# Half of the low parts of a split matrix made by an accumulating DMA instead of VectorE

### What is the reference?

```python
def _cxin_conv(x, a, eps, W, b):
    ax = a @ x
    h = ax + (1.0 + eps[0]) * ax
    for i in range(3):
        h = relu(h @ W[i].T + b[i])
    return h
out1 = _cxin_conv(x, adj, eps1, W1, b1)
out2 = _cxin_conv(x2, adj, eps2, W2, b2)
merged = concatenate((out1, out2), axis=1) @ Wm.T + bm
return layernorm(x + merged, eps=1e-5)
```

### What does the change do?

In the odd groups of chunks 1 to 7 VectorE makes no subtraction. ScalarE writes the rounded value to `a_hi` as before, and then the rounded value times -1 to `a_lo` in a second pass; GpSimd then issues a DMA that reads the raw group from HBM again and adds it to `a_lo` in SBUF. TensorE waits for that transfer in odd groups, and for `a_hi` and `a_lo` group by group where it had waited once for a pair. The load buffer of an odd group is free after the negated pass. The loads of chunk 1 are written out ahead of the loop, and GpSimd, which also issues the stores of the output, does so between the adds.

```diff
--- before.py
+++ after.py
@@ -55,6 +40,8 @@
 NORM_STEP = 13
 EARLY = (4, 2, 0)
 WARM = 8
+ADDED = 4
+VLOW = GROUPS // 2
 
 TAIL = ([(0, 0, None), (0, 1, None), (0, 2, None), (1, 0, None), (0, 3, None)]
         + [(1, n, half) for n in range(1, STAGES) for half in range(2)])
@@ -148,6 +135,8 @@
         first_lo_ready = sem("first_lo_ready")
         a_hi_ready = sem("a_hi_ready")
         a_lo_ready = sem("a_lo_ready")
+        a_neg_ready = sem("a_neg_ready")
+        lo_added = [sem(f"lo_added{k}") for k in range(ADDED)]
         x_hi_ready = sem("x_hi_ready")
         x_lo_ready = sem("x_lo_ready")
         w_hi_ready = sem("w_hi_ready")
@@ -195,11 +184,13 @@
         def _(sp):
             def load_group(c, g):
 
-                if isinstance(c, int) and c == 0:
-                    if g >= LOADS:
-                        sp.wait_ge(a_lo_ready, g - LOADS + 1)
-                else:
-                    sp.wait_ge(a_lo_ready, c * GROUPS + (g - LOADS + 1))
+                if isinstance(c, int) and (c == 0 or (c == 1 and g < LOADS)):
+                    if c * GROUPS + g >= LOADS:
+                        sp.wait_ge(a_lo_ready, c * GROUPS + g - LOADS + 1)
+                elif g % 2 == 0:
+                    sp.wait_ge(a_lo_ready, GROUPS + (c - 1) * VLOW + (g - LOADS) // 2 + 1)
+                else:
+                    sp.wait_ge(a_neg_ready, (c - 1) * VLOW + (g - LOADS) // 2 + 1)
                 sp.dma_start(a_in[:, g % LOADS, :],
                              adj_rows[bass.ds((c * GROUPS + g) * P, P), :]).then_inc(a_loaded[g % LOADS], 16)
 
@@ -224,7 +215,9 @@
                     load_x(g // XPG, 1)
                 if g == 12:
                     sp.dma_start(w_in[:, :, :], wts).then_inc(w_loaded, 16)
-            with sp.Fori(1, CHUNKS) as c:
+            for g in range(GROUPS):
+                load_group(1, g)
+            with sp.Fori(2, CHUNKS) as c:
                 for g in range(GROUPS):
                     load_group(c, g)
 
@@ -258,11 +251,22 @@
             nc.gpsimd.tensor_tensor(w_lo[:, :, :], w_in[:, :, :], w_hi[:, :, :].bitcast(F32),
                                     ALU.subtract).then_inc(w_lo_ready, 1)
             pool.sem_inc(normed_free, 1)
-            with pool.Fori(0, LAST) as m:
-                pool.wait_ge(norm_ready, (m + 1) * TILES)
-                pool.dma_start(out_chunks[:, bass.ds(m, 1), :], normed[:, :]).then_inc(stored, 16)
-                pool.wait_ge(stored, (m + 1) * 16)
-                pool.sem_inc(normed_free, 1)
+
+            def add_rows(c, g):
+                pool.wait_ge(a_neg_ready, (c - 1) * VLOW + g // 2 + 1)
+                pool.dma_start(a_lo[:, g % RING, :], adj_rows[(c * GROUPS + g) * P:(c * GROUPS + g + 1) * P, :],
+                               accum_op=ALU.add).then_inc(lo_added[g // 2 % ADDED], 16)
+
+            for c in range(1, CHUNKS):
+                for g in range(1, GROUPS, 2):
+                    add_rows(c, g)
+                    if c > 1 and g == 7:
+                        pool.wait_ge(stored, (c - 1) * 16)
+                        pool.sem_inc(normed_free, 1)
+                pool.wait_ge(norm_ready, c * TILES)
+                pool.dma_start(out_chunks[:, c - 1, :], normed[:, :]).then_inc(stored, 16)
+            pool.wait_ge(stored, LAST * 16)
+            pool.sem_inc(normed_free, 1)
 
 
         @block.tensor
@@ -275,8 +279,13 @@
                     if g % XPG == 0:
                         pe.wait_ge(x_lo_ready, 2 * (g // XPG) + b + 1)
                 else:
-                    if b == 0 and g % 2 == 0:
-                        pe.wait_ge(a_lo_ready, c * GROUPS + g + 2)
+                    if b == 0:
+                        pe.wait_ge(a_hi_ready, c * GROUPS + g + 1)
+                        if g % 2 == 0:
+                            pe.wait_ge(a_lo_ready, GROUPS + (c - 1) * VLOW + g // 2 + 1)
+                        else:
+                            pe.wait_ge(lo_added[g // 2 % ADDED],
+                                       (c - 1) * (16 * VLOW // ADDED) + 16 * (g // 2 // ADDED + 1))
                     if g == 0:
                         pe.wait_ge(h_ready[b], (c - 1) * STAGES + 1)
                 s = g % RING
@@ -459,6 +468,8 @@
                 if not (isinstance(c, int) and c == 0) or g >= RING:
                     act.wait_ge(group_used, c * GROUPS + (g - RING + 1))
                 nc.scalar.copy(a_hi[:, s, :], a_in[:, g % LOADS, :]).then_inc(a_hi_ready, 1)
+                if not (isinstance(c, int) and c == 0) and g % 2:
+                    nc.scalar.mul(a_lo[:, s, :], a_in[:, g % LOADS, :], -1.0).then_inc(a_neg_ready, 1)
 
             def take_acc(b, m):
                 if b == 0:
@@ -552,6 +563,8 @@
                         dve.wait_ge(hi, g + 1)
                         nc.vector.tensor_tensor(a_lo[:, s, cols], a_in[:, g, cols], a_hi[:, s, cols].bitcast(F32),
                                                 ALU.subtract).then_inc(ready, 1)
+                    return
+                if not (isinstance(c, int) and c == 0) and g % 2:
                     return
                 dve.wait_ge(a_hi_ready, c * GROUPS + g + 1)
                 nc.vector.tensor_tensor(a_lo[:, s, :], a_in[:, g % LOADS, :], a_hi[:, s, :].bitcast(F32),
```

### What did one profiled run look like?

The page is one execution under the profiler, slowest core; times in us unless marked ns, Lnnn a source line. Parts: engine busy times, 40 slices in busy tenths (PEclk is TensorE's granted clock), DMA queues, the critical chain, the costliest instruction groups (busy, mean ns, idle before and its releaser), DMA issues.

```text
span 420.8 us, 5224 instructions
## 1 busy us (share of the span) xinstructions
PE 410.4 (98%) x1807; PEld 337.3 (80%) x1807; DVE 262.2 (62%) x419; ACT 203.1 (48%) x244; POOL 13.5 (3%) x23
## 2 busy tenths in 40 slices
PE   6999999999999999999999999999999999999994
PEld 3788888888888888888888888888888888888884
DVE  2998666548663686628666296645866368564265
ACT  3886454346543563445444464435644455443032
POOL 3103000000000000000000000000000000000000
PEclk9699999999999999999999999999999999999996
DMA  6998854418643385434844266441964248540000
GB/s 215 364 398 337 289 197 137 162 52 285 197 159 131 109 289 180 153 109 170 293 143 150 100 222 252 150 150 61 312 199 150 100 134 309 165 158 8 2 26 25
DMA packets 22441, 74.06 MB, mean 176 GB/s; under 512 B 2656, under 2 KB 2912, under 8 KB 22432
## 3 DMA queue, kind: packets, MB, share of 16 engines
q1 hardware_dynamic: 21744, 72.10, 49.8%
q0 software_dynamic: 688, 1.84, 1.4%
HBM read 71.83 MB, written 2.10 MB: 176 GB/s over the span
## 4 chain that ended last, share of the span: by engine, by line
PE 96%; DMA 2%; DVE 1%; SPq 0%; ACT 0%; issue 0%; DVEq 0%
PE acc L292 28%; PE acc L293 28%; PE acc L296 28%; PE mlp L308 3%; PE mlp L309 2%; PE mlp L312 2%; DMA x_in<-x 2%; PE merged L309 1%; PE merged L308 1%; PE merged L312 1%; PE turned L335 1%; DVE normed L626 0%; SPq L217 0%; DVE x_lo L543 0%; PE acc L324 0%; ACT x_hi L448 0%
## 5 line engine op out<-in xcount | busy, mean ns | idle before, releaser
L292 PE MATMUL acc<-a_hi,x_hi 128*128 128x512 f32 x512 | 202.0, 395 | 3.3 <-DVE x_lo L543 3.0
L293 PE MATMUL acc<-a_hi,x_lo 128*128 128x512 f32 x512 | 200.7, 392 | 0.0
L296 PE MATMUL acc<-a_lo,x_hi 128*128 128x512 f32 x512 | 200.5, 392 | 0.0
L557 DVE TENSOR_TENSOR a_lo<-a_in,a_hi 128x1024 fp32r<-128x1024 f32 x124 | 151.4, 1232 | 53.0 <-ACT a_hi L461 51.6
L461 ACT CAST a_hi<-a_in 128x1024 fp32r<-128x1024 f32 x124 | 127.8, 1046 | 29.6 <-DMA a_in<-adj_t 28.1
L292 PEld LDWEIGHTS acc<-a_hi,x_hi 128*128 128x128 f32 x512 | 96.9, 189 | 25.2 <-DVE x_lo L543 4.3
L296 PEld LDWEIGHTS acc<-a_lo,x_hi 128*128 128x128 f32 x512 | 96.8, 189 | 21.3 <-DVE a_lo L553 0.6
L293 PEld LDWEIGHTS acc<-a_hi,x_lo 128*128 128x128 f32 x512 | 97.0, 189 | 20.2
L477 ACT ACTIVATE h<-mlp,bias_sb 128x512 f32<-128x512 f32 x45 | 30.9, 687 | 91.6 <-PE mlp L312 91.6
L562 DVE CAST h_hi<-h 128x512 fp32r<-128x512 f32 x60 | 25.6, 427 | 68.0 <-ACT h L477 57.9
L566 DVE TENSOR_TENSOR h_lo<-h,h_hi 128x512 fp32r<-128x512 f32 x60 | 41.5, 692 | 2.0
(11 more groups left out here) (110 smaller groups left out, 160.5 us busy)
## 6 DMA issues: line engine op xcount, KB each, us to landing
a_in<-adj_t SPq DMA_DIRECT2D x124, 512.0 KB, 4.0
x_sb<-x SPq DMA_DIRECT2D x8, 256.0 KB, 5.7
a_in<-adj_t SPq DMA_DIRECT2D x8, 256.0 KB, 7.4
x_in<-x SPq DMA_DIRECT2D x8, 256.0 KB, 6.3
out<-normed POOLq DMA_DIRECT2D x7, 256.0 KB, 3.9
w_in<-wts SPq DMA_DIRECT2D x1, 512.0 KB, 6.9
out<-normed SPq DMA_DIRECT2D x2, 128.0 KB, 1.8
bias_sb<-bias POOLq DMA_DIRECT2D x1, 3.0 KB, 3.9
```

What stands on the lines that cost most here:

```text
L292: nc.tensor.matmul(acc[b][:, :], xh, ah, start=(t == 0), stop=False)
L293: nc.tensor.matmul(acc[b][:, :], xl, ah, start=False, stop=False)
L296: last = nc.tensor.matmul(acc[b][:, :], xh, al, start=False, stop=(t == T - 1))
L557: nc.vector.tensor_tensor(a_lo[:, s, :], a_in[:, g % LOADS, :], a_hi[:, s, :].bitcast(F32), ALU.subtract).then_inc(a_lo_ready, 1)
```

### What were the times without the change?

| | |
|---|---|
| median of 3 runs | 418.97 us (418.45 to 421.47) |
| span of the profiled execution | 420.8 us |
| TensorE (PE) busy | 410.4 us, 98% |
| VectorE (DVE) busy | 262.2 us, 62% |
| ScalarE (ACT) busy | 203.1 us, 48% |
| GpSimd (POOL) busy | 13.5 us, 3% |
| moved by DMA | 74.06 MB, 176 GB/s over the span |

### What did the forecast say?

TensorE was taken to bound the kernel, with nothing gained from VectorE; stalls of likely 0.35 us at group 13 in each of 7 chunks, 2.5 us in all, gave 421.5 us, range 418.3 to 435.

### What happened to the run time?

Run time went up by 5.2%.

The changed kernel takes 443.04 us (median of 4 runs, 438.74 to 445.73) against 419.49 us before, 23.5 us more. A run that lies more than 1.5% above the fastest of its kernel is left out of the ratios: here that is the one of 445.73 us, which is also the profiled one (span 443.1 us), and further down one of 439.51 us. The ratio is 1.0517 with a 95% interval of 1.0452 to 1.0582, which is 21.7 us (19.0 to 24.4).

The account below looks back on a forecast made before the run.

Parts of the forecast that it names:

- the bound: TensorE, 96% of the chain of waits; 56 subtractions off VectorE bring nothing, 56 more ScalarE passes cost nothing by themselves.
- the tightest place: Group 13: GpSimd may issue at 137.45 us, TensorE reaches the group at 143.6, leaving 6.15 us.
- A chunk was put at 49.2 us: Chunk length against which the queues' time was set: 24.4 us of adds, counted twice, beside 24.4 of loads.
- the stall at group 13: TensorE's wait for the late adding transfer: 0 to 1.3 us, likely 0.35, in each of 7 chunks, 2.5 us.
- 6.1 alone, 6.1 to 7.5 beside the load: Estimated landing in us of the adding transfer, by itself or beside the load that the same signal releases.
- The two cases that the forecast named: The adding transfer landing alone, 6.1 us, or beside the load released by the same signal, 6.1 to 7.5 us.
- The extra 1.5 us for the second reading: The adding transfer also reads its target: 0.5 MB more at 344 GB/s, 1.5 us on its landing.
- The sum: A stall of 0 to 1.3 us, likely 0.35, in each of 7 chunks: 2.5 us, giving 421.5 us.
- the other places have time enough: Groups 1 and 3 have about 8 us from issue to need, the others 9 to 11.
- the rival that the prediction named: At the chunk boundary transfers queue and land in 8 or 9 us, giving 435 us; no chance of its own.

### Why was the prediction wrong?

The forecast was 421.5 us with a range of 418.3 to 435; the kernel takes 443.04. Both places where the loss arises were named; what a late add costs was set too low.

**The main cause.** The DMA that adds into SBUF lands in about 8 us, and TensorE does not have that long at two places of each chunk: group 13, and groups 1 and 3 at the start of the next chunk. With plain copies of the same size in place of the adds, the transfers landed in 4.6 us and the kernel took 420.94 us, the time of before. With the 35 adds kept that have the time, and groups 1, 3 and 13 on VectorE, it took 421.09. In the changed kernel's profile the stalls are 15.4 us of recorded idle time in 8 waits, plus about 0.15 us each between the modelled end of a matmul and the next start; and the granted clock was 0.53 to 0.61 in the 3.5 us behind four of them, where the matmuls fall behind their pace by about 1.6 us each, 6.4 in all. 15.4 + 1.2 + 6.4 = 23.0 us; the spans of the profiled executions differ by 443.1 - 420.8 = 22.3, and the medians by 23.5. The clock part is that of the profiled execution, which had the lowest mean clock of the four runs (0.975; the others 0.976 to 0.990).

**Right: the bound and the tightest place.** The forecast said that TensorE bounds the kernel, that less work on VectorE brings nothing and that more on ScalarE costs nothing by itself. All three held: with the copies, VectorE was 63.0 us less busy than before and ScalarE 51.2 us more, and the time stayed. Group 13 was named as the tightest place, with 6.15 us from issue to need; it was the tightest, with 5.6 in chunk 2 and 4.2 in the last chunk. A chunk was put at 49.2 us, and the stores of the kernel before come every 49.7.

**Mis-sized: the stall at group 13.** The step that failed first is the stall of "0 to 1.3 us, likely 0.35" in each chunk, the landing of the add less the time that TensorE has. It was 1.0 to 2.7 us. The time at hand was 0.5 us shorter than forecast in chunk 2, and the landing, given as "6.1 alone, 6.1 to 7.5 beside the load", was 8.2 at group 13 of chunk 2 (5.3 to 8.3 over the chunks). The two cases that the forecast named were not far off: with only group 13's add in the kernel, it landed in 6.8 to 7.5 us beside the loads, and in 5.4 in the last chunk, where none are left. But that alone gave stalls of 1.2 to 1.9 us and 434.75 us for the kernel, since the landing lay at the upper end and not at 6.5, and the time at hand was shorter. The adds of the groups around it, which brought the landing to 8.2, had no term.

The extra 1.5 us for the second reading was nearly right as occupancy. With the 5.9 us of the old GpSimd transfers (1.4% of 420.8) taken off, 37.6% of 443.1 us is 2.87 us of all 16 engines for one add; the copy takes 1.50 by the same sum, and the load 1.52, so the add costs 1.9 times a copy. At group 15, with the shortest landings, the add took 5.1 to 5.5 us and the copy 3.5 to 3.8, about 1.7 more, which is what 1.37 us of occupancy and 0.33 of GpSimd's longer issue (0.86 against 0.53 us) add up to. Beside the loads at group 13 the difference to the copy was 2.6 us (7.0 against 4.4) and with all adds 3.8. So the part beyond 1.7 us comes with the other transfers; how they hold each other up inside the queues no run shows.

The Trainium skill (Collectives: The Full Stack, "The bandwidth ceiling: the fold count and why AG ≠ RS ≠ AR") says of a reduce-scatter between cores that it runs at half the rate of a gather since its add needs two source reads, not since the addition takes time. The 1.9 times of this case agrees in size; no run here shows the reads themselves. The Trainium skill's page on plain transfers (DMA: Bandwidth & Descriptors, "Anatomy of one DMA — SWDGE (gpsimd) path") gives about 2.0 us plus the bytes at 436 GB/s, by which 512 KB is an estimated 3.2 us; the copies measured 3.5 at the least and 4.6 in the median, and the measurement decides.

**Left out: what a stall does to the clock.** The sum had the idle time of a stall and nothing behind it. Of the seven stalls at group 13, the three shorter ones (1.0, 1.5 and 2.4 us) kept the granted clock at 1.00 in the following 3.5 us; the four of 2.5 to 2.7 us were followed by matmuls of 0.43 us. With group 13 started earlier, a stall of 2.1 us in the last chunk was followed by them too, so the length alone does not decide. With the stall filled by ten dummy matmuls the pace stayed at 0.23 us; from store to store a chunk took 52.2 us with them, 54.1 without, and 49.7 before the change. The fillers cost 16.0 us themselves, and the whole time, 439.88 us against 443.04, is no proof of a gain, as the intervals overlap. By the Trainium skill (TensorE: Matmul & The Clock Gate, "What's actually happening") the throttled clock is the default state and activity releases it; the trace agrees, as the clock came back to 0.99 under running matmuls and never fell where the stall was filled.

**Wrong in its verdict: the other places have time enough.** Groups 1 and 3 were given "about 8" us and passed as covered. At the start of a chunk ScalarE catches up, its loads follow at once, the adds come on top, and the DMA share is 1.0. With group 13 back on VectorE, adds landed there in 9.2 and 10.1 us and loads in 9.8, and TensorE was ready 7.8 us after the issue. This is the rival that the prediction named, transfers queueing at the boundary and landing in 8 or 9 us, priced at 435. In the changed kernel it hardly shows (one wait of 0.18 us), since each stall at group 13 gives those transfers time. It shows once the first is cured: with group 13 started 5.4 us earlier the kernel still took 434.95 us, with group 13 back on VectorE 431.5. The copies took 7.8 and 7.7 us at the same place and came just in time, so the full queues are part of it. The two places do not add up in the traces: the waits for groups 1 and 3 are 0.2 us in all in the changed kernel, and 6.2 with group 13 on VectorE. By the ratios, group 13's adds alone cost 14.3 us, all the others without it 11.5, together 25.8, and both at once 21.7; that difference by itself is within the intervals.

### What carries over to other kernels?

An engine off the critical path is worth relieving only if the way round it is not slower for the data: here a subtraction of 1.22 us was replaced by a pass of 1.06 us and a transfer of 8. Compare landing with the time from issue to need group by group, and at the tightest place of each stage, with the queues as busy as the change will make them. When a stall is cured and the time does not come back, look one stage on for what it had been hiding; and test a DMA that computes against a copy of the same bytes, which separates the operation from the traffic in one run.

### What did the runs show of the hardware that was not expected?

- A DMA of 512 KB that adds into SBUF occupied the queues for 2.87 us (all 16 engines), a copy for 1.50. It landed in 5.1 to 5.5 us where a copy took 3.5 to 3.8, in 6.8 to 7.5 with loads but no other add near, and in a median of 8.1 (5.1 to 10.2) with 56 of them. GpSimd took 0.86 us to issue it and 0.53 for the copy.
- Adding 56 copies, 29 MB or 40% more traffic, cost the loads next to nothing (landing 4.0 before, 4.2 with them) and the kernel nothing, though at the start of a chunk the copies took 5.6 to 8.7 us. The 56 adds took the loads to 5.6 us.
- A TensorE that had been busy without a break stood idle for 2.5 to 2.7 us in four chunks, and the granted clock was 0.53 to 0.61 over the 3.5 us behind each. Behind the other three stalls at that place, 1.0 to 2.4 us, it was 1.00; in another kernel of this case it fell behind an idle time of 2.1 us.
